# The hops' one-hots built four steps at a time, by one comparison with broadcast operands

## What was changed

One `tensor_tensor` comparison writes the one-hots of four steps, with the row of column numbers broadcast over the four steps and the four destination columns broadcast over 128 columns. It stands at the first step of each four, ahead of their merges. The one-hot buffers grow from 4 to 16, the semaphore counts fours, and the three one-hots ahead of each hop are gone. The merge stays as it is.

```diff
-AHEAD = 3
-OHR = 4
+QUADS = 4
...
                     for j in range(U):
-                        pe.wait_ge(onehots, i * U + (oh_base(k) + j + 1))
+                        if j % 4 == 0:
+                            pe.wait_ge(onehots, i * (U // 4) + (k * (S // 4) + j // 4 + 1))
                         pe.wait_ge(added, i * U + (k * S + j + 1))
                         pe.wait_ge(gathered[j], i * 16 + (16 * k * (S // U) + 16))
-                        nc.tensor.matmul(main[j % 4][:, 0:C + 1], oh[:, (j % OHR) * P:(j % OHR + 1) * P],
+                        nc.tensor.matmul(main[j % 4][:, 0:C + 1], oh[:, j % (4 * QUADS) * P:(j % (4 * QUADS) + 1) * P],
                                          ring3[:, j, 0:C + 1], start=True, stop=True).then_inc(products_done, 1)
...
-            def onehot(col, at):
-                return nc.vector.tensor_scalar(oh[:, at * P:(at + 1) * P], iota[:, :], dloc[:, col], None,
-                                               ALU.is_equal).then_inc(onehots, 1)
+            def onehot_quad(k, first, q):
+
+                dve.wait_ge(products_done, first + (CR + k * S + 4 * (q + 1 - QUADS)))
+                at = (q % QUADS) * 4 * P
+                nc.vector.tensor_tensor(
+                    oh[:, at:at + 4 * P].rearrange("p (k n) -> p k n", n=P),
+                    iota[:, :].rearrange("p (o n) -> p o n", o=1).to_broadcast([P, 4, P]),
+                    dloc[:, bass.ds(first + 4 * q, 4)].rearrange("p (k o) -> p k o", o=1).to_broadcast([P, 4, P]),
+                    ALU.is_equal).then_inc(onehots, 1)
...
-                for s in range(AHEAD):
-                    onehot(slice(s, s + 1), s)
                 with nc.vector.Fori(0, S // U) as i:
                     for j in range(U):
                         if j % 4 == 0:
                             pk = dve.value_load(tpk[0:1, bass.ds(i * (U // 4) + j // 4, 1)], min_val=0,
                                                 max_val=(1 << 24) - 1)
 
-                        dve.wait_ge(products_done, i * U + (CR + k * S + j))
-                        onehot(bass.ds(i * U + j + AHEAD, 1), (j + AHEAD) % OHR)
+                        if j % 4 == 0:
+                            onehot_quad(k, i * U, j // 4)
                         t = tile_number((pk >> (6 * (j % 4))) & 63)
                         merge(t, j, k, i)
```

More of the change, by code:

```diff
@@ L351, in gnn @@
         SLOT_ROWS = 32 * P
-        def oh_base(k):
-            return k * (S + AHEAD)
         def slot_index(value):
@@ L1296, in conv @@
                 dve.wait_ge(table_stored, tables_done(k))
-                if k:
-                    dve.wait_ge(onehots, oh_base(k))
                 if slots:
                     dve.wait_ge(w_in, 32 * (k + 1))
-                for s in range(AHEAD):
-                    onehot(slice(s, s + 1), s)
                 with nc.vector.Fori(0, S // U) as i:
```

## What the kernel has to compute

```python
h = x
for i in range(3):
    h = h * out_norm[:, None]
    h = segment_sum(h[src], dst, num_segments=N)
    h = h * in_norm[:, None]
    h = h @ W[i] + b[i]
    if i < 2:
        h = relu(h)
```

## Baseline

| what | value |
|---|---|
| median of three runs | 8926.01 us (8910.09 to 8935.63) |
| profiled execution, its own time | 8901.53 us |
| its span | 8899.7 us |
| VectorE busy | 4247.1 us (48%) |
| TensorE matmul busy | 4762.7 us (54%) |
| GpSimd busy | 4163.4 us (47%) |
| one-hots of the hops (L1243) | first at 274.3 us, last at 5448.5 us |
| mean granted clock of TensorE | 0.699 |

### One profiled run, no edit

How to read it: one execution, slowest core, us unless ns; L and a number is a source line. 1 busy time by engine, 2 the same in 40 slices (tenths; PEclk the granted TensorE clock), 3 DMA queues, 4 the chain that set the end, 5 groups by cost and what they waited for, 6 DMA issues and landing times. The chain is left out here.

```text
span 8899.7 us, 127302 instructions
## 1 busy us (share of the span) xinstructions
PE 4762.7 (54%) x15765; PEld 2795.3 (31%) x15766; DVE 4247.1 (48%) x13349; ACT 2266.1 (25%) x7188; POOL 4163.4 (47%) x4393
## 2 busy tenths in 40 slices
PE   2344444454444444544444446467667764677664
PEld 1122222232222222322222223344444442444442
DVE  8343333343333333433333336355656663566557
ACT  2100000002000000010000000266666634666664
POOL 2444444433444444334554541355555535555554
PEclk9966666677666666776666667766777676677766
DMA  1322222212222222122222222223333313333333
GB/s 44 99 68 68 70 71 68 69 55 73 71 71 71 71 70 71 54 84 69 70 73 68 72 70 65 80 77 80 83 83 84 81 62 85 82 84 84 84 81 106
DMA packets 370549, 661.01 MB, mean 74 GB/s; under 512 B 128978, under 2 KB 236176, under 8 KB 369904
## 3 DMA queue, kind: packets, MB, share of 16 engines
q0 software_dynamic: 200128, 549.85, 22.4%
q1 hardware_dynamic: 169808, 106.00, 4.1%
HBM read 593.21 MB, written 60.96 MB: 74 GB/s over the span
## 5 line engine op out<-in xcount | busy, mean ns | idle before, releaser
L641 POOL DMA_INDIRECT ring<-conv_tab,idx x2496 | 2363.2, 947 | 2771.8 <-PE main L933 1936.5
L933 PE MATMUL main<-ring,oh 128*128 128x257 f32 x4992 | 2122.5, 548 | 1781.7 <-DVE oh L1243 1257.9
L655 POOL DMA_INDIRECT ring<-attn_tab,idx x1664 | 1598.2, 960 | 1217.5 <-PE main L1071 615.4
L1258 DVE SCALAR_TENSOR_TENSOR acc<-acc,keep,main 128x257 f32 x2496 | 1205.1, 483 | 1933.3 <-issue 1613.7
L933 PEld LDWEIGHTS main<-ring,oh 128*128 128x128 f32 x4992 | 1094.9, 256 | 2771.1 <-DVE oh L1243 1988.7
L1071 PE MATMUL main<-ring,oh 128*128 128x264 f32 x3328 | 1451.1, 553 | 318.5 <-ACT ring L826 146.8
L1243 DVE TENSOR_SCALAR oh<-iota,dloc 128x128 f32<-128x128 f32 x2505 | 733.8, 293 | 823.5 <-issue 694.7
L1251 DVE TENSOR_TENSOR acc<-acc,main 128x264 f32 x1664 | 710.9, 427 | 654.2 <-PE main L1071 250.9
L826 ACT ACTIVATE ring<-ring 128x64 f32<-128x64 f32 x3328 | 911.3, 339 | 46.1 <-issue 46.1
L1071 PEld LDWEIGHTS main<-ring,oh 128*128 128x128 f32 x3328 | 693.8, 256 | 538.5 <-issue 238.9
L730 ACT ACTIVATE oh<-tmp,onorm 128x256 f32<-128x256 f32 x202 | 102.6, 508 | 2782.6 <-DVE tmp L1290 2642.3
(11 more groups left out here) (233 smaller groups left out, 3466.3 us busy)
## 6 DMA issues: line engine op xcount, KB each, us to landing
ring<-conv_tab,idx POOLq DMA_INDIRECT x2496
ring<-attn_tab,idx POOLq DMA_INDIRECT x1664
conv_tab<-oh SPq DMA_DIRECT2D x202, 128.0 KB
attn_tab<-oh SPq DMA_DIRECT2D x14, 910.0 KB
ring<-attn_tab SPq DMA_DIRECT2D x14, 896.0 KB, 4.8
sfl<-start_rows SPq DMA_DIRECT2D x424, 8.0 KB
efl<-end_rows SPq DMA_DIRECT2D x424, 8.0 KB
conv_tab<-acc SPq DMA_DIRECT2D x7, 896.0 KB
```

Of the source, the lines that this page charges most:

```text
L641: pool.indirect_dma_start(ring3[:, j, 0:C], None, conv_tab[k][0:NT * P, :], bass.IndirectOffsetOnAxis(ap=idx[:, j:j + 1], axis=0)).then_in ...
L655: pool.indirect_dma_start(ring3[:, j, 0:TW], None, attn_tab[l], bass.IndirectOffsetOnAxis(ap=idx[:, j:j + 1], axis=0)).then_inc(group_in[j ...
L933: nc.tensor.matmul(main[j % 4][:, 0:C + 1], oh[:, (j % OHR) * P:(j % OHR + 1) * P], ring3[:, j, 0:C + 1], start=True, stop=True).then_inc( ...
L1258: nc.vector.scalar_tensor_tensor(out=a, in0=a, scalar=keep[:, bass.ds(i * U + j, 1)], in1=main[j % 4][:, 0:C + 1], op0=ALU.mult, op1=ALU.a ...
```

## On the chip

New time over old: 1.0555, so slower.

The changed kernel takes 9417.87 us (median of 8 runs, 9390.68 to 9437.47) against 8924.76 us of before measured beside it (8 runs): a ratio of 1.0555, 95% interval 1.0536 to 1.0573. It is slower by about 493 us, above the predicted range.

What follows compares the result with a forecast made beforehand. VectorE's instruction stream was taken as the bound. 17.5 + 11.3 x 1.2 = 31.1 us a group against 30, about 170 us more over 156 groups, 110 kept, gave 9035 us, between 8690 and 9300.

Steps and rivals of the forecast that it cites:

- the lead is gone: In the hops, one-hots were built three steps ahead; now a quad is built right before its own products, so VectorE waits.
- the length of a quick quad: In the hops, comparison, load, four products and merge wait: 5.4 us at the low clock, 3.8 at the high, against 3.7 before.
- the blend: In the hops, 1.2 us a step taken from the low-clock and high-clock quads, giving 31.1 us a group against 30.
- the slow stretch: 17.5 us a group during GpSimd's gathers, when VectorE slows; perhaps 4.7 steps pass instead of four.
- fewer VectorE instructions on one-hots are time saved: In the hops, one 0.69 us comparison replaces four one-hots of 293 ns each, saving 0.48 us per four steps.
- The strongest other side: In the hops, stalls follow VectorE's instruction count, new waits hide: about 27 us a group, 8460 us; faster by over 0.3%: 0.34.

## Afterwards

### Why the prediction was right in its direction and wrong in its size

**The main cause, foreseen: the lead is gone.** Before, one-hots stood three steps ahead of the merges. The changed kernel builds four of them immediately ahead of the merges that need their products, so VectorE and TensorE take turns: in a quick quad (a comparison and its four merges, outside the long gaps that VectorE has during gathers) VectorE idles for 1.6 to 1.8 us until the first product is there, and TensorE idles until the next comparison. Over the hops VectorE's wait for TensorE ahead of the merges grew from 158.2 to 1198.3 us, and the time from 8924.76 to 9417.87 us. This is shown from both sides. With the same comparison one quad ahead the kernel took 8823.1 us against 8993.6 us of before on that chip (ratio 0.9816), and that wait fell to 225.9 us. With the former one-hots, four in a row at the changed kernel's place, it took 9944.11 us (1.1057). The broadcast comparison is not the culprit. Nor is TensorE's clock, whose mean in the hops fell from 0.68 to 0.62: a quad took 5.64 us at full clock too, against 3.65 us for four steps before.

**The step that failed: the length of a quick quad.** For such a quad the prediction reckoned 5.4 us at TensorE's low clock (its terms add up to 5.3) and 3.8 us at the high one, and from both 1.2 us a step, 4.8 us a quad. Measured are 6.06 and 5.64 us. Two terms were too small.
- From the comparison's start to the first merge it took 1.85 us at the low clock (0.69 comparison, 0.3 load, 0.86 product). The trace has 2.46 us, and 2.32 us at the high clock. At the low clock the first product was signalled 1.45 us after the comparison's end, in place of 0.3 + 0.86, and the merge started 0.32 us after that, behind register instructions of its own line, for which the sum had no term. The 0.86 us was the spacing of products in a row, and the latency of the first is longer.
- At the high clock merges were to follow one another at TensorE's pace, 0.49 us. They start 0.82 us apart: each waits for the merge before it (`added`, by which two merges into the same tile stay in order), which takes 0.48 us, and behind that wait stand three register instructions, with which most of the other 0.33 us passes. So the high clock, which halves the eight passes from 3.77 to 1.97 us, shortens the quad by only 0.42 us: 2.32 + 3 x 0.82 + 0.87 = 5.65 us. The granted clock mattered little to the quad.

Its own figure for the low clock, without the blend, gives 32.8 us a group of 16 steps (17.5 us for the slow stretch during gathers, and 11.3 quick steps of 1.35 us), 2.8 us more than before and some 430 us over 156 groups, near the measured 493. That it comes so near is partly luck: the quads were longer than 5.4 us, and more merges passed during the gathers than forecast (below), and the two errors pull against each other. The blend with the high clock made it 170 us, and the prediction kept 110 of them.

**Also wrong: that fewer VectorE instructions on one-hots are time saved.** The prediction booked 0.48 us saved per four steps. One-hots ran in the 0.33 us between a merge's end and the next merge's start, and that gap stays. With no one-hots in the loop at all, merges were 0.82 us apart and the whole kernel was only 2.7% faster. The gap is mostly not the semaphore's: in the changed kernel's trace 0.04 us pass from a merge's end to the first of the three register instructions behind the wait, and 0.29 us from there to the next merge (medians of 437 places with a gap of 0.25 to 0.36 us). The Trainium skill, VectorE: DVE Perf Modes, section "The DRAIN you can't avoid", says that a read right after a write on VectorE needs a semaphore or an operation between; the kernel has the semaphore, and no run here goes without it. The section also reports eight copies in a row that took no longer with a semaphore after each than with one after the last; the trace agrees so far that the wait itself leaves only the 0.04 us. What it would gain to have the register instructions ahead of the wait wasn't tried.

**The strongest other side did not come.** It held that the gaps of 3 to 4 us in which VectorE stands still during gathers go with the number of its instructions, and that with fewer of them the time falls to 8460 us. With every one-hot and its address instructions gone the kernel stayed at 0.973 of before. Gaps of over 1.9 us between VectorE's operations, summed from the third hop's timeline, came to 13.8 us a group before, to 15.2 us with no one-hots, and to 10.3 us in the changed kernel, which has more instructions than the one without one-hots. So they do not follow the number of instructions.

**Part of the loss was given back, and not where it was expected.** In the same tally a group took 30.1 us before and 32.8 us after. Outside the large gaps it grew from 16.3 to 22.5 us, in them it fell from 13.8 to 10.3 us: in the 17 us of a gather burst that follow its first 5 us, 6.3 merges pass in place of 3.4 (4.7 steps had been forecast). Why the gaps shrink, and what makes VectorE's register instructions take 0.7 us during gathers, stays open. So does what the comparison built a quad ahead gains its 1.8% from: its quick quad, 3.9 to 4.3 us, is no shorter than before, but 4.8 merges pass in the same 17 us.

### What to carry to other kernels

When small producer operations are merged into one for several consumers, move the merged operation ahead by as much as the small ones stood ahead; else two engines that overlapped take turns, and here that cost 5.5% where the same instruction one quad earlier gained 1.8%. Before saving an operation, look whether it runs in a gap that something else sets: the start-to-start distance of its neighbours (0.80 us with it, 0.82 us without) says what it is worth, its busy time doesn't. Look too at what stands between a wait and the instruction that it guards: here register instructions, 0.29 of 0.82 us. And take a latency from the row in which the consumer waits for it, not from the spacing of a pipelined run.

### What was not expected of the hardware

The comparison slows the gathers that it meets. From 4350 to 5600 us, in the third hop of the changed kernel, the 93 gathers during which a comparison ran took 1.07 us on average, up to 1.47 us, and the other 517 took 0.946 us; in the kernel before gathers beside a one-hot took 0.948 us. The Trainium skill, SBUF — State Buffer, section "SBUF: two separate sides", tells of a port pair that VectorE and GpSimd hold exclusively, a VectorE operation with two inputs from SBUF among others, against a GpSimd operation that reads SBUF. The comparison has two such inputs and the former one-hot one beside its column of scalars, and a gather reads its row indices from SBUF; the trace agrees in direction, with 0.12 us more for a gather on average. That the port pair is the cause was not tested. It cost GpSimd 34 us over the hops (2397.6 against 2363.2 us), on an engine that waited for 3186.6 us anyway.
